# A state-space layer on eight cores: where the sums of states 12 to 14 stand on TensorE, and where VectorE gates the first token tile

## The chip, the cores and the metric

The kernel runs on all 8 cores of one Trainium2 chip as one program. Each core has the engines TensorE (PE in the profile, its weight loads apart as PEld), VectorE (DVE), ScalarE (ACT), GpSimd (POOL) and SyncE (SP, which issues most transfers). The cores don't talk to each other. The metric is the device time in microseconds (us) of the slowest core.

## The reference

The input is four sequences of 1024 tokens by 256 channels. Cut to what matters:

```python
xn = layernorm(x)
xc = silu(causal_conv4(xn) + conv_b)
delta = softplus(xc @ Wd.T + bd)
B = xc @ Wb.T; C = xc @ Wc.T               # 16 states each
A = -exp(log_a)
h[t] = exp(A * delta[t]) * h[t-1] + (delta[t] * xc[t]) * B[t]   # for each channel and state
y[t] = sum over the 16 states of h[t] * C[t]
gate = sigmoid(xn @ Wg.T + bg)
out = x + (y * gate) @ Wo.T + bo + (xn @ int4(kernel) + bias) + (xn @ a) @ b
```

## The kernel before

Each core has half of one sequence, T = 512 tokens (`MAIN`), and the other half in front of it as `PREFIX`, from which it makes only the state at its own start, `h0`. Channels lie on the 128 partitions in two halves (h = 0, 1); the tokens are cut into TT = 4 tiles of 128, and two tiles make a pair (PAIRS = 2, j = 0, 1). Everything is fp32. There is no scheduler: the order in each engine's queue is the order in which it is written, and an engine waits on counting semaphores.

The main loop goes over the 16 states n. For each state:

- ScalarE makes the decays (`exps`, L448). GpSimd makes u*B in token layout (`ub_tok`, L345), some of its tiles on ScalarE (L466), and multiplies the prefix's decays by u (L339).
- TensorE turns u*B into channel layout, one half at a time (`turn_ub`, L827), spreads B over the partitions for the prefix (`fill_b`, L799), turns the states `hist` that the scan made into token layout, one pair of tiles at a time (`turn_states`, L862), and adds the products of earlier states with C into the two PSUM banks of y (`sum_states`, L872, which turns them back while it accumulates).
- VectorE makes `h0` (`start_state`, L647) and scans each half (`scan`, L663).
- ScalarE multiplies the turned states by C, one pair at a time (`times_c`, L456), from PSUM into `hc_tok`, which has two slots.

State 15 (`LAST`) goes another way: it isn't turned. C of state 15 is spread over the partitions (`fill_c_last`, L799, then copied by ScalarE to `c_last`, L532), and GpSimd multiplies `hist` by it, one tile at a time (`hc_last`, L399). Its scans are cut in two pieces of 256 tokens for each half: the pieces of tokens 0 to 255 of both halves, then those of tokens 256 to 511 of both. GpSimd's tiles 0 and 1 wait for the first pieces, tiles 2 and 3 for the second. Then for each tile VectorE adds `hc_last` to y in PSUM (L741), and multiplies by the gate into `yg` (L743). The add waits for two things: the products of state 14 of its pair must have been added by TensorE (`summed`), and `hc_last` of its tile must be there. TensorE multiplies each tile of `yg` by Wo (`project_out`, L881, four records in the trace for each tile). VectorE adds the residual (L750) for tiles 0 and 1 together, then for tile 2, then for tile 3, and SyncE stores each of the three.

What feeds the first gated tile, besides `hc_last`, is this on TensorE behind the last turn of u*B: the sums of state 12, the turn of the states 14, the spread of C, the sums of 13 and of 14, then `project_out`.

Of the kernel before, what the change touches and what calls it, by code (L numbers as in the profile page):

```python
# [8 lines left out]
ACT = mybir.ActivationFunctionType  # L9
# [5 lines left out]
P = 128  # L15
# [6 lines left out]
def build_program(L, D, STATE, TAPS, RANK):  # L22
    nc = bass.Bass("TRN2", target_bir_lowering=False)
    HALVES = D // P
    T = L // 2
    TT = T // P
# [4 lines left out]
    SLOTS = 5  # L31
    HIST = 3
    TOKS = 3
    RING = 2
    PAIRS = TT // 2
    PT = T // PAIRS
# [3 lines left out]
    LAST = STATE - 1  # L40
# [15 lines left out]
    with ExitStack() as ctx:  # L56
        def sb(name, shape, dt=F32):
            return ctx.enter_context(nc.sbuf_tensor(name, shape, dt))

        def sem(name):  # L60
            return ctx.enter_context(nc.semaphore(name))
# [4 lines left out]
        ident = consts[:, 0:P]  # L66
# [34 lines left out]
        exps = sb("exps", [P, SLOTS, HALVES, 2, T])  # L101
        ub_tok = sb("ub_tok", [P, TOKS, TT, D])
        hist = sb("hist", [P, HIST, HALVES, T])
        h0 = sb("h0", [P, STATE, HALVES])
        hc_tok = sb("hc_tok", [P, 2, TT, D])
        c_last = sb("c_last", [P, T])
        hc_last = sb("hc_last", [P, HALVES, T])

# [31 lines left out]
        hT_ps = banks[:, 4:6].rearrange("p k (t d) -> p (k t) d", d=D)  # L140
# [5 lines left out]
        def ub_ps(i):  # L146
            return banks[:, 1 + i % RING]

# [55 lines left out]
        summed = sem("summed")  # L204
        gate_done = sem("gate_done")
        gate_ready = sem("gate_ready")
# [38 lines left out]
        def slot(n):  # L245
            return exps[:, n % SLOTS]

        def hist_slot(n):
            return hist[:, n % HIST]

        def ub_tok_slot(n):
            return ub_tok[:, n % TOKS]

        def tiles_of_act(n):

            return 2 if n == 1 else 0 if n % 4 == 1 else 1
# [31 lines left out]
        def _(pool):  # L288
# [52 lines left out]
            def times_b(n):  # L341
                if n - TOKS >= 1:
                    pool.wait_ge(ub_turned, HALVES * (n - TOKS))
                for tt in range(TT - tiles_of_act(n)):
                    ins = nc.gpsimd.tensor_scalar(ub_tok_slot(n)[:, tt], u_tok[:, tt], bc_tok[:, tt, n:n + 1], 0.0,  # L345
                                                  ALU.mult, ALU.add)
                ins.then_inc(ub_pool, 1)
# [56 lines left out]
        def _(act):  # L404
# [44 lines left out]
                                     scale=a_col[:, h, n:n + 1]).then_inc(exps_ready, 1)  # L449

            def times_c(n, j):
                if n >= 2:
                    act.wait_ge(summed, PAIRS * (n - 2) + j + 1)
                act.wait_ge(hist_turned, PAIRS * n + j + 1)
                for tt in (2 * j, 2 * j + 1):
                    ins = nc.scalar.activation(hc_tok[:, n % 2, tt], hT_ps[:, tt], ACT.Identity,  # L456
                                               scale=bc_tok[:, tt, STATE + n:STATE + n + 1])
                ins.then_inc(hc_ready, 1)

            def times_b_last(n):  # L460
                if tiles_of_act(n) == 0:
                    return
                if n - TOKS >= 1:
                    act.wait_ge(ub_turned, HALVES * (n - TOKS))
                for tt in range(TT - tiles_of_act(n), TT):
# [16 lines left out]
            for pad in range(PAD):  # L482
                ins = nc.scalar.copy(xn[:, MAIN, :, pad:pad + 1], past_ps[:, :, PAD - 1 - pad:PAD - pad])
# [43 lines left out]
            for n in range(1, STATE):  # L527

                times_c(n - 1, 0)
                if n == LAST:  # L530
                    act.wait_ge(c_last_done, 1)
                    nc.scalar.copy(c_last[:], b_ps).then_inc(c_last_ready, 1)  # L532
                times_c(n - 1, 1)
                if n + 3 < STATE:
                    for h in range(HALVES):
                        exponentials(n + 3, h)
                    times_b_last(n + 3)
                if n == 7:
                    act.wait_ge(linear_done, 1)
                    nc.scalar.copy(linear_sb[:], linear_ps).then_inc(linear_copied, 1)  # L540

        @block.vector
        def _(dve):
# [106 lines left out]
            def scan(n, h, j=0, parts=1):  # L650

                if n >= HIST:
                    dve.wait_ge(hist_turned, PAIRS * (n - HIST + 1))
                i = HALVES * n + h
                tok = slice(j * T // parts, (j + 1) * T // parts)
                if j == 0:
                    dve.wait_ge(h0_ready, i + 1)
                    dve.wait_ge(exps_ready, i + 1)
                    dve.wait_ge(ub_first, h + 1) if n == 0 else dve.wait_ge(ub_turned, i - HALVES + 1)
                else:  # L660
                    dve.wait_ge(scanned, HALVES * (n + j) + h - 1)
                start = hist_slot(n)[:, h, tok.start - 1:tok.start] if j > 0 else h0[:, n, h:h + 1]
                nc.vector.tensor_tensor_scan(hist_slot(n)[:, h, tok], slot(n)[:, h, MAIN, tok],  # L663
                                             ub_ps(i)[:, tok], start, ALU.mult, ALU.add).then_inc(scanned, 1)
# [58 lines left out]
            for n in range(1, STATE):  # L723
# [4 lines left out]
                for h in range(HALVES):  # L728
                    if n < LAST:
                        scan(n, h)  # L730
                    else:
                        scan(n, h, 0, PAIRS)
            for h in range(HALVES):
                scan(LAST, h, 1, PAIRS)
            dve.wait_ge(gate_ready, HALVES)
            for tt in range(TT):
                tok = slice(tt * P, (tt + 1) * P)
                sums = y_ps(tt // 2)[:, :, (tt % 2) * P:(tt % 2 + 1) * P]
                dve.wait_ge(summed, PAIRS * (LAST - 1) + tt // 2 + 1)
                dve.wait_ge(hc_last_ready, tt + 1)  # L740
                nc.vector.tensor_tensor(sums, hc_last[:, :, tok], sums, ALU.add).then_inc(last_added, 1)  # L741
                dve.wait_ge(last_added, tt + 1)
                nc.vector.scalar_tensor_tensor(out=yg[:, :, tok], in0=gate_t[:, :, tok], scalar=1.0, in1=sums,  # L743
                                               op0=ALU.add, op1=ALU.mult).then_inc(yg_ready, 1)
            dve.wait_ge(xb_ready, 1)
            first_tile = 0
            for n, tiles in enumerate(OUT_TILES):
# [9 lines left out]
        def _(pe):  # L757
# [50 lines left out]
            def fill_c_last():  # L808

                pe.wait_ge(h0_ready, HALVES * STATE)  # L810
                spread(b_ps, bc_tok, STATE + LAST).then_inc(c_last_done, 1)
# [8 lines left out]
            def turn_ub(n, h):  # L820
                i = HALVES * n + h
                pe.wait_ge(ub_pool, n)
                pe.wait_ge(ub_act, acts_up_to(n))

                pe.wait_ge(scanned, i - RING + 1)
                for tt in range(TT):
                    ins = nc.tensor.transpose(ub_ps(i)[:, tt * P:(tt + 1) * P],  # L827
                                              ub_tok_slot(n)[:, tt, h * P:(h + 1) * P], ident[:])
                ins.then_inc(ub_turned, 1)
# [26 lines left out]
            def turn_states(n):  # L856
                for j in range(PAIRS):

                    pe.wait_ge(u_tok_ready, j + 1) if n == 0 else pe.wait_ge(hc_ready, PAIRS * (n - 1) + j + 1)
                    for h in range(HALVES):  # L860
                        for tt in (2 * j, 2 * j + 1):
                            ins = nc.tensor.transpose(hT_ps[:, tt, h * P:(h + 1) * P],  # L862
                                                      hist_slot(n)[:, h, tt * P:(tt + 1) * P], ident[:])
                    ins.then_inc(hist_turned, 1)

            def sum_states(n, j):
                if n == 0:
                    pe.wait_ge(gate_ready, HALVES)
                pe.wait_ge(hc_ready, PAIRS * n + j + 1)
                for h in range(HALVES):  # L870
                    for t in range(2):
                        ins = nc.tensor.matmul(y_ps(j)[:, h, t * P:(t + 1) * P],  # L872
                                               hc_tok[:, n % 2, 2 * j + t, h * P:(h + 1) * P], ident[:],
                                               is_transpose=True,
                                               start=(n == 0 and h == 0 and t == 0),
                                               stop=(n == LAST - 1 and h == HALVES - 1 and t == 1))
                ins.then_inc(summed, 1)
# [26 lines left out]
            for h in range(HALVES):  # L904
                ins = nc.tensor.transpose(past_ps[:, h], xn_tok[:, PREFIX, 0, h * P:(h + 1) * P], ident[:])
# [59 lines left out]
            for h in range(HALVES):  # L965
                pe.wait_ge(scanned, HALVES * (LAST - 1) + h + 1)
                turn_ub(LAST, h)
            sum_states(LAST - 3, 0)
            sum_states(LAST - 3, 1)
            turn_states(LAST - 1)  # L970
            fill_c_last()
            for n in (LAST - 2, LAST - 1):
                for j in range(PAIRS):
                    sum_states(n, j)
            pe.wait_ge(wo_halved, 1)
# [43 lines left out]
```

## Time and profile before

| | us |
|---|---|
| median of 3 runs | 105.35 |
| lowest and highest of them | 105.11, 108.7 |
| the profiled execution's own time | 105.14 |
| span of its slowest core (core 5), first to last instruction | 103.3 |
| spans of its eight cores | 101.9 to 103.3 |
| busy on core 5: PE, PEld, DVE, ACT, POOL | 90.7, 70.0, 87.6, 81.9, 80.3 |

The device time is the span of the slowest core and what lies around it, here 1.8 us. All rows in the section below are of core 5. A busy PE includes matmuls that overlap in its pipeline, so the time that one takes of the engine is read from start to start.

### The profile page before, as it was taken

Reading aid. Unit: us, or ns where it says so; the run is one execution under the profiler, and the core shown is the slowest. Engines: PE = TensorE matmul, PEld = TensorE weight load, DVE = VectorE, ACT = ScalarE, POOL = GpSimd, SP = SyncE. Lnnn points to the kernel's source line nnn. Section 1 sums busy time; section 2 is a strip of 40 time slices with the busy share of each in tenths; the row PEclk is TensorE's granted clock in tenths of the full one; section 3 lists DMA queues with packets and bytes.
Section 4 is the critical chain, followed back from the end, with each engine's and each line's share of the span. In section 5 each row is a group of like instructions: output and inputs, shape, how many; then the busy total and the mean of one; then the engine's idle time right before and its main releaser. Section 6 shows DMA issues by size and latency. Waiting matters only on the chain.

```text
span 103.3 us, 2411 instructions; the slowest of 8 cores (101.9 to 103.3 us)
## 1 busy us (share of the span) xinstructions
PE 90.7 (88%) x588; PEld 70.0 (68%) x588; DVE 87.6 (85%) x162; ACT 81.9 (79%) x145; POOL 80.3 (78%) x111
## 2 busy tenths in 40 slices
PE   3994869989999999489889999999999998999790
PEld 1341536334899448269779999889999876888560
DVE  0247787999996999999999989999999989995771
ACT  0511995749999999999999999999999999948000
POOL 3032486883799999999999999999999999962800
PEclk9999999999976999999999999999999999999999
DMA  0969700000000000000000000000000000000005
GB/s 10 193 150 327 266 29 3 0 3 3 6 0 0 0 0 0 0 0 6 3 0 0 3 6 0 0 0 0 6 3 0 0 0 3 6 0 0 0 0 203
DMA packets 1948, 3.18 MB, mean 31 GB/s; under 512 B 256, under 2 KB 640, under 8 KB 1936
## 3 DMA queue, kind: packets, MB, share of 16 engines
q1 hardware_dynamic: 1488, 2.39, 8.6%
q10 hardware_dynamic: 448, 0.65, 2.3%
q8 instruction: 5, 0.08, 0.3%
q14 instruction: 7, 0.06, 0.2%
HBM read 2.51 MB, written 0.52 MB: 29 GB/s over the span
## 4 chain that ended last, share of the span: by engine, by line
PE 42%; POOL 21%; issue 14%; DMA 7%; ACT 6%; DVE 6%; ACTq 1%; POOLq 0%; DVEq 0%
PE banks L827 10%; PE banks L862 10%; PE banks L872 9%; POOL exps L339 9%; DMA consts_sb<-consts 7%; POOL ub_tok L345 7%; PE banks L799 4%; PE banks L881 4%; PE banks L850 3%; DVE banks L602 2%; POOL u L369 2%; POOL exps L334 2%; POOL q_val L376 2%; DVE acc L583 1%; ACTq L407 1%
## 5 line engine op out<-in xcount | busy, mean ns | idle before, releaser
L663 DVE TENSOR_TENSOR_SCAN hist<-exps,h,banks 128x512 f32<-128x512 f32 (+1 forms) x32 | 38.2, 1235 | 0.5 <-PE banks L827 0.3
L448 ACT ACTIVATE exps<-steps,a_col 128x1024 f32<-128x1024 f32 x32 | 35.7, 1200 | 0.0
L339 POOL TENSOR_TENSOR exps<-exps,u 128x1024 f32<-128x1024 f32 x13 | 30.7, 2365 | 0.3 <-ACT exps L448 0.2
L456 ACT ACTIVATE hc_tok<-banks,bc_tok 128x256 f32<-128x256 f32 x60 | 24.3, 532 | 1.9 <-PE banks L862 1.8
L345 POOL TENSOR_SCALAR ub_tok<-u_tok,bc_tok 128x256 f32<-128x256 f32 x47 | 21.6, 473 | 0.0
L647 DVE SCALAR_TENSOR_TENSOR exps<-exps,banks 128x512 f32<-128x512 f32 x32 | 20.6, 679 | 1.1 <-POOL exps L339 0.8
L827 PE MATMUL banks<-consts_sb,ub_tok 128*128 128x128 f32 x120 | 17.5, 276 | 2.8 <-POOL ub_tok L345 1.3
L827 PEld LDWEIGHTS banks<-consts_sb,ub_tok 128*128 128x128 f32 x120 | 13.0, 141 | 5.7 <-issue 5.5
L862 PE MATMUL banks<-consts_sb,hist 128*128 128x128 f32 x120 | 16.3, 274 | 0.3
L872 PE MATMUL banks<-consts_sb,hc_tok 128*128 128x128 f32 x120 | 15.6, 273 | 0.3 <-ACT hc_tok L456 0.3
L862 PEld LDWEIGHTS banks<-consts_sb,hist 128*128 128x128 f32 x120 | 13.5, 141 | 1.7 <-issue 0.9
L872 PEld LDWEIGHTS banks<-consts_sb,hc_tok 128*128 128x128 f32 x120 | 13.5, 141 | 0.5 <-issue 0.5
L799 PE MATMUL banks<-consts_sb,bp_tok 128*128 128x128 f32 x64 | 10.1, 283 | 1.0 <-DVE exps L647 0.9
L889 PE MATMUL banks<-warm 128*128 128x512 bf16 x28 | 8.3, 460 | 1.7 <-POOL warm L296 1.7
L799 PEld LDWEIGHTS banks<-consts_sb,bp_tok 128*128 128x128 f32 x64 | 7.6, 142 | 2.4 <-issue 2.4
L308 POOL TENSOR_TENSOR rstd<-var_eps,minus_half 128x2 f32<-128x2 f32 x4 | 2.8, 695 | 8.1 <-DVE neg_mean L571 8.1
L778 PE MATMUL banks<-xc,WdT 128*128 128x512 f32 x16 | 7.3, 601 | 0.5 <-ACT xc L436 0.4
L334 POOL TENSOR_TENSOR exps<-exps,u 128x512 f32<-128x512 f32 x6 | 7.7, 1300 | 0.0
L562 DVE BATCH_NORM_STATS2 stats<-x_tok 128x6 f32<-128x256 f32 x8 | 3.0, 417 | 5.3 <-DMA x_tok<-x 5.3
L466 ACT ACTIVATE ub_tok<-u_tok,bc_tok 128x256 f32<-128x256 f32 x13 | 7.1, 556 | 0.1
L889 PEld LDWEIGHTS banks<-warm 128*128 128x128 bf16 x28 | 3.1, 114 | 6.0 <-issue 4.2
L778 PEld LDWEIGHTS banks<-xc,WdT 128*128 128x128 f32 x16 | 2.9, 189 | 4.9 <-issue 4.8
(105 smaller groups left out, 119.6 us busy)
## 6 DMA issues: line engine op xcount, KB each, us to landing
x_tok<-x SPq DMA_DIRECT2D x2, 128.0 KB, 3.0
x_tok<-x ACTq DMA_DIRECT2D x2, 128.0 KB, 4.8
x_tok<-x SPq DMA_DIRECT2D x1, 256.0 KB, 6.4
kern_sb<-kern SPq DMA_DIRECT2D x1, 256.0 KB, 7.7
x_tok<-x ACTq DMA_DIRECT2D x1, 256.0 KB, 8.2
WdT<-wd_t SPq DMA_DIRECT2D x1, 256.0 KB, 8.2
WgT<-wg_t SPq DMA_DIRECT2D x1, 256.0 KB, 8.6
bias_sb<-bias SPq DMA_DIRECT2D x1, 256.0 KB, 8.8
```

The lines of the kernel that those rows point to most:

```text
L339: nc.gpsimd.tensor_tensor(eu, eu, u[:, PREFIX], ALU.mult).then_inc(eu_ready, HALVES)
L345: ins = nc.gpsimd.tensor_scalar(ub_tok_slot(n)[:, tt], u_tok[:, tt], bc_tok[:, tt, n:n + 1], 0.0, ALU.mult, ALU.add)
L448: nc.scalar.activation(slot(n)[:, h], steps[:, h], ACT.Exp, scale=a_col[:, h, n:n + 1]).then_inc(exps_ready, 1)
L456: ins = nc.scalar.activation(hc_tok[:, n % 2, tt], hT_ps[:, tt], ACT.Identity, scale=bc_tok[:, tt, STATE + n:STATE + n + 1])
L647: nc.vector.scalar_tensor_tensor(out=eu, in0=eu, scalar=1.0, in1=b_ps, op0=ALU.mult, op1=ALU.mult, accum_out=h0[:, n, h:h + 1]).then_inc(h ...
L663: nc.vector.tensor_tensor_scan(hist_slot(n)[:, h, tok], slot(n)[:, h, MAIN, tok], ub_ps(i)[:, tok], start, ALU.mult, ALU.add).then_inc(sca ...
L778: ins = nc.tensor.matmul(delta_ps(c, e), WdT[:, h, e * P:(e + 1) * P], xc[:, c, h], start=(h == 1), stop=(h == 0))
L799: ins = nc.tensor.transpose(to[:, tt * P:(tt + 1) * P], tok[:, tt, n:n + 1].broadcast_to([P, P]), ident[:])
L827: ins = nc.tensor.transpose(ub_ps(i)[:, tt * P:(tt + 1) * P], ub_tok_slot(n)[:, tt, h * P:(h + 1) * P], ident[:])
L862: ins = nc.tensor.transpose(hT_ps[:, tt, h * P:(h + 1) * P], hist_slot(n)[:, h, tt * P:(tt + 1) * P], ident[:])
L872: ins = nc.tensor.matmul(y_ps(j)[:, h, t * P:(t + 1) * P], hc_tok[:, n % 2, 2 * j + t, h * P:(h + 1) * P], ident[:], is_transpose=True, st ...
L889: nc.tensor.matmul(warm_ps, warm[:, 0:P], warm[:], start=True, stop=True)
```

## The change

Three edits. On TensorE the sums of state 12, which stood between the last turn of u*B (state 15) and the turn of state 14, stand behind the spread of C, ahead of those of states 13 and 14. `hc_tok` gets a third slot (4 KB in each partition), and `times_c` waits for the sums of three states before instead of two. On VectorE the add and the gate of tile 0 stand ahead of the last piece of the scans, that of half 1 and tokens 256 to 511; the wait for the gates moves ahead of the second pieces.

```diff
+    HCS = 3
-        hc_tok = sb("hc_tok", [P, 2, TT, D])
+        hc_tok = sb("hc_tok", [P, HCS, TT, D])
             def times_c(n, j):
-                if n >= 2:
-                    act.wait_ge(summed, PAIRS * (n - 2) + j + 1)
+                if n >= HCS:
+                    act.wait_ge(summed, PAIRS * (n - HCS) + j + 1)
...
-            for h in range(HALVES):
-                scan(LAST, h, 1, PAIRS)
-            dve.wait_ge(gate_ready, HALVES)
-            for tt in range(TT):
+
+            def gate(tt):
                 tok = slice(tt * P, (tt + 1) * P)
                 sums = y_ps(tt // 2)[:, :, (tt % 2) * P:(tt % 2 + 1) * P]
                 dve.wait_ge(summed, PAIRS * (LAST - 1) + tt // 2 + 1)
...
+            dve.wait_ge(gate_ready, HALVES)
+            scan(LAST, 0, 1, PAIRS)
+
+            gate(0)
+            scan(LAST, 1, 1, PAIRS)
+            for tt in range(1, TT):
+                gate(tt)
             dve.wait_ge(xb_ready, 1)
...
             for h in range(HALVES):
                 pe.wait_ge(scanned, HALVES * (LAST - 1) + h + 1)
                 turn_ub(LAST, h)
-            sum_states(LAST - 3, 0)
-            sum_states(LAST - 3, 1)
             turn_states(LAST - 1)
             fill_c_last()
-            for n in (LAST - 2, LAST - 1):
+            for n in (LAST - 3, LAST - 2, LAST - 1):
                 for j in range(PAIRS):
                     sum_states(n, j)
```

Seven lines more stand ahead of TensorE's part in the changed file, so L827, L862, L872 and L881 of before are L834, L869, L879 and L888 there.

TensorE before, from the second half of the last turn of u*B (`ub_tok`) on; `hist` is the turn of state 14, `bc_tok` the spread of C, `hc_tok` the sums.

```order
L827 MATMUL banks<-consts_sb,ub_tok 128x128 [waits scanned,ub_pool,ub_act]
L827 MATMUL banks<-consts_sb,ub_tok 128x128 x3
L872 MATMUL banks<-consts_sb,hc_tok 128x128 [waits hc_ready]
L872 MATMUL banks<-consts_sb,hc_tok 128x128 x3
L872 MATMUL banks<-consts_sb,hc_tok 128x128 [waits hc_ready]
L872 MATMUL banks<-consts_sb,hc_tok 128x128 x3
L862 MATMUL banks<-consts_sb,hist 128x128 [waits hc_ready]
L862 MATMUL banks<-consts_sb,hist 128x128 x3
L862 MATMUL banks<-consts_sb,hist 128x128 [waits hc_ready]
L862 MATMUL banks<-consts_sb,hist 128x128 x3
L799 MATMUL banks<-consts_sb,bc_tok 128x128 [waits h0_ready]
L799 MATMUL banks<-consts_sb,bc_tok 128x128 x3
```

The same place on TensorE in the changed kernel.

```order
L834 MATMUL banks<-consts_sb,ub_tok 128x128 [waits scanned,ub_pool,ub_act]
L834 MATMUL banks<-consts_sb,ub_tok 128x128 x3
L869 MATMUL banks<-consts_sb,hist 128x128 [waits hc_ready]
L869 MATMUL banks<-consts_sb,hist 128x128 x3
L869 MATMUL banks<-consts_sb,hist 128x128 [waits hc_ready]
L869 MATMUL banks<-consts_sb,hist 128x128 x3
L806 MATMUL banks<-consts_sb,bc_tok 128x128 [waits h0_ready]
L806 MATMUL banks<-consts_sb,bc_tok 128x128 x3
L879 MATMUL banks<-consts_sb,hc_tok 128x128 [waits hc_ready]
L879 MATMUL banks<-consts_sb,hc_tok 128x128 x3
```

Eight instructions of L872 moved from ahead of twelve others to behind them; 24 of them stand in a row now before `project_out`, where there were 16.

VectorE before, from the scans of state 15 to the second tile's gate.

```order
L663 SCALAR_TENSOR_TENSOR hist<-exps,h,banks 128x256 [waits hist_turned,h0_ready,exps_ready,ub_turned] x2
L663 SCALAR_TENSOR_TENSOR hist<-exps,hist,banks 128x256 [waits hist_turned,scanned] x2
L741 TENSOR_TENSOR banks<-hc_last,banks 128x2x128 [waits gate_ready,summed,hc_last_ready]
L743 SCALAR_TENSOR_TENSOR yg<-gate_t,banks 128x2x128 [waits last_added]
L741 TENSOR_TENSOR banks<-hc_last,banks 128x2x128 [waits summed,hc_last_ready]
L743 SCALAR_TENSOR_TENSOR yg<-gate_t,banks 128x2x128 [waits last_added]
```

The same place on VectorE in the changed kernel.

```order
L664 SCALAR_TENSOR_TENSOR hist<-exps,h,banks 128x256 [waits hist_turned,h0_ready,exps_ready,ub_turned] x2
L664 SCALAR_TENSOR_TENSOR hist<-exps,hist,banks 128x256 [waits gate_ready,hist_turned,scanned]
L740 TENSOR_TENSOR banks<-hc_last,banks 128x2x128 [waits summed,hc_last_ready]
L742 SCALAR_TENSOR_TENSOR yg<-gate_t,banks 128x2x128 [waits last_added]
L664 SCALAR_TENSOR_TENSOR hist<-exps,hist,banks 128x256 [waits hist_turned,scanned]
L740 TENSOR_TENSOR banks<-hc_last,banks 128x2x128 [waits summed,hc_last_ready]
L742 SCALAR_TENSOR_TENSOR yg<-gate_t,banks 128x2x128 [waits last_added]
```

One scan of 256 tokens stands between the first gate and the second add, behind the first add's two waits.

## Rows read from the trace of the kernel before

**Rows 1.** Waits from 86 us on: who waited for whom, us, times, longest.

```profile
POOL hc_last L399 <- ACT c_last L532: 3.0, 1, 3.0
ACT hc_tok L456 <- PE banks L862: 1.8, 1, 1.8
DVE banks L741 <- POOL hc_last L399: 1.3, 1, 1.3
```

**Rows 2.** The chain that ended last, in order of time: start, us, what.

```profile
91.87 0.87 PE banks L872 x8
92.75 0.45 PE banks L862 x4
...
93.28 0.83 ACT hc_tok L456 x2
...
94.15 0.59 ACT c_last L532
...
94.94 0.73 POOL hc_last L399
...
95.77 0.44 DVE banks L741
...
96.31 0.43 DVE yg L743
...
96.87 3.71 PE banks L881 x16
...
100.68 0.42 DVE xn_tok L750
```

**Rows 3.** Timeline of PE at the end: start, us, instructions [idle before].

```profile
91.25 0.63 PE L827 MATMUL banks<-consts_sb,ub_tok 128*128 128x128 f32 x4 [0.22 <-issue]
...
92.58 1.04 PE L862 MATMUL banks<-consts_sb,hist 128*128 128x128 f32 x8
93.46 0.60 PE L799 MATMUL banks<-consts_sb,bc_tok 128*128 128x128 f32 x4
93.89 1.47 PE L872 MATMUL banks<-consts_sb,hc_tok 128*128 128x128 f32 x12
95.62 0.63 PE L872 MATMUL banks<-consts_sb,hc_tok 128*128 128x128 f32 x4 [0.25 <-ACT hc_tok L456]
```

**Rows 4.** Timeline of ACT, the products of state 13 with C.

```profile
89.95 1.57 ACT L456 ACTIVATE hc_tok<-banks,bc_tok 128x256 f32<-128x256 f32 x4
```

**Rows 5.** Timeline of DVE at the end.

```profile
91.80 1.38 DVE L663 TENSOR_TENSOR_SCAN hist<-exps,h,banks 128x256 f32<-128x256 f32 x2
93.10 1.36 DVE L663 TENSOR_TENSOR_SCAN hist<-exps,hist,banks 128x256 f32<-128x256 f32 x2
...
96.64 0.42 DVE L741 TENSOR_TENSOR banks<-hc_last,banks 128x256 f32<-128x256 f32 x1
97.17 0.42 DVE L743 SCALAR_TENSOR_TENSOR yg<-gate_t,banks 128x256 f32<-128x256 f32 x1
...
98.90 0.42 DVE L743 SCALAR_TENSOR_TENSOR yg<-gate_t,banks 128x256 f32<-128x256 f32 x1
99.24 1.02 DVE L750 TENSOR_TENSOR xn_tok<-banks,xb 128x512 f32<-128x512 f32 x2
```

**Rows 6.** Timeline of POOL at the end.

```profile
94.94 2.78 POOL L399 TENSOR_TENSOR hc_last<-hist,c_last 128x256 f32<-128x256 f32 x4 [2.95 <-ACT c_last L532]
```

**Rows 7.** Busy time by stretch: PE, PEld, DVE, ACT, POOL, then granted clock, DMA.

```profile
30.00:32.00 2.00, 2.00 (x11) 2.00 (x12) 1.15 (x3) 2.00 (x3) 1.84 (x3) 0.50 0.00 0
...
96.00:101.20 5.20, 3.94 (x19) 2.72 (x17) 4.26 (x11) 0.00 (x0) 1.72 (x3) 1.00 0.07 25
```

**Rows 8.** Timeline of PE, two groups of transposes in the stretch with the low clock.

```profile
30.23 1.09 PE L799 MATMUL banks<-consts_sb,bc_tok 128*128 128x128 f32 x4
31.11 1.06 PE L815 MATMUL banks<-consts_sb,u 128*128 128x128 f32 x4
```

More of the change, by code:

```diff
@@ L451, in times_c @@
             def times_c(n, j):
-                if n >= 2:
-                    act.wait_ge(summed, PAIRS * (n - 2) + j + 1)
+                if n >= HCS:
+                    act.wait_ge(summed, PAIRS * (n - HCS) + j + 1)
                 act.wait_ge(hist_turned, PAIRS * n + j + 1)
                 for tt in (2 * j, 2 * j + 1):
-                    ins = nc.scalar.activation(hc_tok[:, n % 2, tt], hT_ps[:, tt], ACT.Identity,
+                    ins = nc.scalar.activation(hc_tok[:, n % HCS, tt], hT_ps[:, tt], ACT.Identity,
                                                scale=bc_tok[:, tt, STATE + n:STATE + n + 1])
@@ L872, in sum_states @@
                         ins = nc.tensor.matmul(y_ps(j)[:, h, t * P:(t + 1) * P],
-                                               hc_tok[:, n % 2, 2 * j + t, h * P:(h + 1) * P], ident[:],
+                                               hc_tok[:, n % HCS, 2 * j + t, h * P:(h + 1) * P], ident[:],
                                                is_transpose=True,
```

## The prediction, written before the run

> **What bounds the kernel now.** I read the waits of the last 17 us first, then the chain that ended last, then the timeline of each engine from 88 us on. In the waits the only long ones before the end are on ScalarE, GpSimd and VectorE, each for the one before it: ScalarE waits 1.8 us for the turn of state 14, GpSimd 3.0 us for `c_last`, VectorE 1.3 us for the first `hc_last` [rows 1]. The chain says the same in order [rows 2]: sums of state 12 on TensorE (0.87), first half of the turn of state 14 (0.45), two products with C (0.83), the copy of `c_last` (0.59), the first `hc_last` (0.73), add (0.44), gate (0.43), then all of `project_out` (3.71) and the last residual add. So up to the first gate the end is set by a chain through four engines, and behind it by TensorE: 16 records in 3.71 us are 0.93 for each tile, and it never waits, since a gate follows the one before in 0.86 (97.17 less 96.31 [rows 2, 5]), less than 0.93.
>
> The main loop, everything up to 88 us, isn't touched in effect. There TensorE's own order has the sums of state n-2 ahead of the turn of state n. So whoever has waited for the turn has waited for the sums too, and the wait that `times_c` loses was never the last one. I cost the third slot at nothing; the cover is that order, which the change breaks only at state 14, where the third slot is what makes it legal.
>
> **Part one, the sums of state 12 behind.** What it removes from the chain is 8 transposes, 0.87 us [rows 2]. The turn of state 14 can start at about 91.71 instead of 92.58 [rows 3] if its other input is there. It waits for the products of state 13, four instructions from 89.95 to 91.52 [rows 4], so they are in time, though with only 0.2 us to spare: less than 0.1 of delay is possible here. Everything behind shifts by 0.87: the products of 14 to 92.41, `c_last` to 93.28, the first `hc_last` to 94.07, its end to 94.80. The add started 0.10 after that end before (94.94 + 0.73 = 95.67, then 95.77 [rows 2]), so by this branch it starts at 94.90.
>
> But the add has a second wait, for the sums of state 14 of its pair, and they stand behind everything on TensorE. Before, TensorE ran from 91.25 to 95.36 without a pause: the turn of u*B, 8 sums, 8 turns, 4 spreads, then 12 sums in 1.47 from 93.89 [rows 3]. The edit changes the order of this work and not its amount. The same 36 instructions end at the same 95.36, at 0.11 us from start to start. That branch used to be 0.31 ahead of `hc_last` and is now the later one. With 0.10 for the hand-over (100.58, the end of `project_out`, to 100.68 for the last residual [rows 2]; 0.08 from the turn to ScalarE) the first add starts at 95.46, against 95.77. So of 0.87 that are removed, 0.31 reach the first add, and 0.56 are lost to a wait that took the place of the old one. Bounds: 0.87 if the sums were not last after all, and 0 if the hand-over from TensorE took 0.4.
>
> By the Trainium skill ("Perfetto Trace Analysis", the part on the Tensor Engine instruction) TensorE's end in a profile is an estimate, and the acknowledgement from PSUM and the semaphore come behind it. The hand-overs above already contain this; the rule is a reason to doubt the branch of 94.90, not to favour it.
>
> **Part two, the first gate ahead of the last scan piece.** Before, both second pieces ran in VectorE's idle time: 93.10 to 94.46, and then it waited for `hc_last` [rows 1, 5]. Now only one does. Behind it VectorE stands at the first add with its waits until 95.46, 1.7 us later, and the last scan piece is queued behind the add and the gate. It cost nothing where it stood, and is now in series between the first and the second gate; GpSimd's `hc_last` of tiles 2 and 3 waits for it too. What would have to be true for a gain is that the first add was being kept by the scans; it was kept by `hc_last`, with 1.3 us of idle in between. So this part brings nothing ahead.
>
> Its price, with T the start of the first add:
> - The gate starts at T+0.54 and ends at T+0.97, and `project_out` starts at T+1.10, as before (95.77, 96.31, 96.87 [rows 2]). Its first tile is done at T+2.03.
> - The scan starts where the second add did, T+0.87 (96.64), and takes 0.64 of the queue (1.36 for two with an end of 0.72, so 0.64 from start to start [rows 5]). The second add starts at T+1.51, the second gate 0.53 later at T+2.04, its end is T+2.46, and TensorE takes the tile 0.14 later at T+2.60. That is a pause of 0.57. The tile is done at T+3.53.
> - Tile 2 goes through GpSimd: the scan ends at T+1.59, `hc_last` starts at T+1.7 and takes 0.73 (four in 2.78, 0.68 from start to start [rows 6]), so the add starts at T+2.53 instead of the T+2.38 that VectorE alone would give. The gate ends at T+3.48, TensorE starts at T+3.62 and is done at T+4.55.
> - Tile 3: the add is at T+3.40, the gate's end at T+4.35, in time for T+4.55. The last tile is done at T+5.48.
>
> Before it was done at T+4.81 (96.87 + 3.71 = 100.58, less 95.77 [rows 2]). The price is 0.67. Bounds: 0.45, if the scan overlaps the gate more than an add does, and 0.9, if GpSimd's start behind the scan takes 0.3 rather than 0.1. What follows the last tile is as before: VectorE's first residual add starts 0.34 behind the last gate's start (98.90, 99.24 [rows 5]), at T+4.27, takes 0.68, and the second one is over at about T+5.3, ahead of the last at T+5.58. The stores keep their distances within 0.1.
>
> **The sum.** -0.31 + 0.67 = +0.36. Against the profiled execution's own 105.14 (span 103.3 and 1.8 around it) that gives 105.50 us. The median of the three runs is 105.35, 0.2 above that execution; I take 105.5, and leave the 0.2 to the range.
>
> **Rivals.**
> - *The removed work is worth its full length.* If the sums of state 14 reach the first add early enough (TensorE's records are packed, but their ends are modelled), T is 94.90 and the result is 105.14 - 0.87 + 0.67 = 104.9. Against it: 36 instructions can't end before 95.36 unless they run faster than 0.11 each, which they do nowhere in these rows. 0.12.
> - *Nothing moves.* The scan is hidden better than I think (0.45) and the sums come a little sooner; both effects cancel within 0.1: 105.1 to 105.2. This is also what would be seen if the gate of tile 0 were worth something to TensorE, which then has 0.6 us more for tile 0. 0.13.
> - *Slower by far: TensorE's clock falls at the end.* Place: `project_out`. It used to run without a pause at a granted clock of 1.00, behind a pause of 0.6 us; now it has a pause of 0.76 ahead (95.80, when the last sums end, to 96.56) and one of 0.57 after the first tile. At a granted 0.50, which this trace has at 30 to 32 us [rows 7], four transposes take 0.88 from start to start [rows 8] against 0.43 for four now (93.46 to 93.89 [rows 3]), so a tile would take 1.86 instead of 0.93. If the clock falls behind the first tile, three tiles cost 2.8 more: 108.3. If only for the last one, 106.4. It decides from the second tile of `project_out` on. Against it: the pause of 0.6 ahead of `project_out` now, and the one of 0.22 ahead of the last turn of u*B, come with a clock of 1.00 in the last stretch [rows 3, 7]. 0.04.
>
> The Trainium skill states that the slow clock is TensorE's resting state and that only activity lifts it ("TensorE: Matmul & The Clock Gate", What's actually happening). By that rule a stretch with more pauses is nearer to the fall, which is the last rival; the row of the last stretch shows 1.00 with one such pause.
>
> **How the numbers follow.** The forecast, both mechanisms as worked out, has 0.71 and covers 105.2 to 105.9 by its bounds (0.87 to 0 for the first part cut to what is likely, 0.45 to 0.9 for the second, and 0.2 for where the median lies). Full worth 0.12 (104.7 to 105.1), nothing moves 0.13, clock 0.04. A range of 104.8 to 106.1 leaves out the clock, the lower part of full worth and a little of the forecast. A measurement of this kernel tells about 2% from no change, that is 103.2 and 107.5. No case reaches 103.2: even with the full 0.87 and no price at all it is 104.3. So faster 0.01, the same 0.95, slower 0.04 from the clock.
>
> **What the changed profile would show.** The turn of state 14 starting right behind the turn of u*B, and ScalarE's wait for it 0.87 shorter. The first add's wait put down to TensorE (the sums of state 14, L879) and no longer to GpSimd. 24 sums in a row. A scan between the first gate and the second add, and GpSimd idle for about 1.7 us between its second and third `hc_last`. A pause of 0.5 to 0.6 in `project_out` behind its first tile, put down to VectorE's `yg`, and a smaller one behind the second. I am wrong if the first add is released by `hc_last`, if `project_out` runs in one piece, or if the loop before 88 us takes another time than before.

## The result and the profile after

| | before | changed |
|---|---|---|
| median, 23 runs each | 106.15 | 106.54 |
| lowest of them | 104.84 | 105.69 |
| profiled execution, own time | 105.14 | 106.54 |
| its slowest core's span | 103.3 | 104.7 |

The ratio of the changed kernel to the one before is 1.0075, 95% interval 1.0046 to 1.0103: slower by about 0.8 us, less than the 2% from which the prediction would call it slower. The medians hold also executions in which one die ran at a lower granted clock, which the ratio leaves out: 9 of the 23 of the changed kernel are such, and the other 14 have a median of 106.05. 106.54 lies outside the stated range (104.8 to 106.1), and the movement is about twice the forecast 0.36 (0.8 by the ratio).

The spans of the eight cores differ by more than the change is worth. I therefore read the change in a length that has almost no scatter. D is the time from the start of the second half of the last turn of u*B to the end of `project_out`, on TensorE. It is 9.31 to 9.33 on the eight cores of before and 9.94 to 9.96 on those of the changed kernel: 0.63 us more. T is the start of VectorE's first add, counted from the same start. The cores differ in when they come to this point: 89.5 to 92.0 us in the changed profile.

The end of the changed kernel on TensorE, core 6, the slowest: start, us, instructions [idle before]. It answers to [rows 3].

```profile
92.02 0.63 PE L834 MATMUL banks<-consts_sb,ub_tok 128*128 128x128 f32 x4 [0.23 <-issue]
92.48 1.04 PE L869 MATMUL banks<-consts_sb,hist 128*128 128x128 f32 x8
93.36 0.60 PE L806 MATMUL banks<-consts_sb,bc_tok 128*128 128x128 f32 x4
93.79 2.78 PE L879 MATMUL banks<-consts_sb,hc_tok 128*128 128x128 f32 x24
97.42 1.10 PE L888 MATMUL banks<-WoT,yg 128*128 128x256 f32 x4 [0.84 <-DVE yg L742]
98.93 3.05 PE L888 MATMUL banks<-WoT,yg 128*128 128x256 f32 x12 [0.41 <-DVE yg L742]
```

The turn of state 14 follows the turn of u*B at once, all 24 sums stand in a row, and `project_out`, one piece of 16 records before, is broken behind its first tile. VectorE and GpSimd on the same core, which answer to [rows 5, 6]:

```profile
93.87 0.72 DVE L664 TENSOR_TENSOR_SCAN hist<-exps,hist,banks 128x256 f32<-128x256 f32 x1
96.32 0.43 DVE L740 TENSOR_TENSOR banks<-hc_last,banks 128x256 f32<-128x256 f32 x1 [1.72 <-POOL hc_last L400]
96.85 0.42 DVE L742 SCALAR_TENSOR_TENSOR yg<-gate_t,banks 128x256 f32<-128x256 f32 x1
97.19 0.74 DVE L664 TENSOR_TENSOR_SCAN hist<-exps,hist,banks 128x256 f32<-128x256 f32 x1
97.85 0.41 DVE L740 TENSOR_TENSOR banks<-hc_last,banks 128x256 f32<-128x256 f32 x1
98.36 0.42 DVE L742 SCALAR_TENSOR_TENSOR yg<-gate_t,banks 128x256 f32<-128x256 f32 x1
98.90 0.43 DVE L740 TENSOR_TENSOR banks<-hc_last,banks 128x256 f32<-128x256 f32 x1
```

```profile
94.84 1.41 POOL L400 TENSOR_TENSOR hc_last<-hist,c_last 128x256 f32<-128x256 f32 x2 [2.08 <-ACT c_last L533]
98.08 1.41 POOL L400 TENSOR_TENSOR hc_last<-hist,c_last 128x256 f32<-128x256 f32 x2 [1.82 <-DVE hist L664]
```

VectorE stands for 1.72 us with a ready scan queued behind its first add, and the scan then runs in series, at 97.19. GpSimd, which made its four products without a pause, now stops for 1.82 us for that scan. The waits of this kernel, to be set beside [rows 1]:

```profile
...
POOL hc_last L400 <- ACT c_last L533: 2.1, 1, 2.1
POOL hc_last L400 <- DVE hist L664: 1.8, 1, 1.8
DVE banks L740 <- POOL hc_last L400: 1.7, 1, 1.7
PE banks L888 <- DVE yg L742: 1.2, 2, 0.8
...
ACT hc_tok L457 <- PE banks L869: 0.9, 1, 0.9
```

ScalarE's wait for the turn of state 14 is halved, 1.8 to 0.9, which is the 0.87 that the edit took from the chain. The third row has to be read with care. The first product of GpSimd had ended by 95.6 (94.84 and about 0.7), 0.7 us ahead of the add. Two things can have made the profile name GpSimd, and the runs don't separate them: its wait stands second in the queue, and the second product happens to end at 96.25, just ahead of the add. What the add waited for are the sums of state 14. The 20th of the 24 sums, the last of the first pair, ends at 96.13: 93.79, plus 19 steps of 0.109, plus 0.27. The pair order and the swapped waits below confirm this.

The granted clock at the end, same columns as [rows 7]:

```profile
93.00:102.50 9.50, 7.73 (x49) 6.05 (x47) 6.81 (x15) 2.17 (x5) 2.82 (x4) 1.00 0.02 9
```

It is 1.00, with both pauses in it.

### The profile page after: what moved, and what is told of

It reads as the page before. It is cut to its first block, busy times and chain, and to the rows that moved or that the text cites. A ratio compares the mean times of both kernels' runs of the same rounds, so it can differ in the third digit from the quotient of the medians.

```text
span 104.7 us, 2409 instructions; the slowest of 8 cores (102.3 to 104.7 us)
## 1 busy us (share of the span) xinstructions
PE 92.1 (88%) x588; PEld 69.7 (67%) x588; DVE 87.7 (84%) x162; ACT 81.9 (78%) x145; POOL 80.4 (77%) x111
## 4 chain that ended last, share of the span: by engine, by line
PE 39%; issue 12%; ACT 12%; DVE 11%; POOL 10%; DMA 9%; ACTq 2%; DVEq 0%; POOLq 0%
PE banks L834 11%; PE banks L869 10%; DMA x_tok<-x 9%; PE banks L879 8%; ACT exps L449 5%; PE banks L806 4%; POOL exps L340 4%; POOL ub_tok L346 3%; PE banks L857 3%; DVE hist L664 3%; PE banks L888 3%; DVE acc L584 2%; DVE banks L603 2%; ACT hc_tok L457 2%; ACTq L408 1%
## 5 line engine op out<-in xcount | busy, mean ns | idle before, releaser
L449 ACT ACTIVATE exps<-steps,a_col 128x1024 f32<-128x1024 f32 x32 | 36.5, 1245 | 0.0
L457 ACT ACTIVATE hc_tok<-banks,bc_tok 128x256 f32<-128x256 f32 x60 | 25.2, 586 | 1.0 <-PE banks L869 0.9
L834 PE MATMUL banks<-consts_sb,ub_tok 128*128 128x128 f32 x120 | 17.6, 276 | 2.9 <-issue 1.1
L834 PEld LDWEIGHTS banks<-consts_sb,ub_tok 128*128 128x128 f32 x120 | 13.1, 141 | 5.8 <-issue 5.7
L869 PE MATMUL banks<-consts_sb,hist 128*128 128x128 f32 x120 | 16.4, 274 | 0.4
L879 PE MATMUL banks<-consts_sb,hc_tok 128*128 128x128 f32 x120 | 15.2, 273 | 0.0
L869 PEld LDWEIGHTS banks<-consts_sb,hist 128*128 128x128 f32 x120 | 13.5, 141 | 1.8 <-issue 1.2
L879 PEld LDWEIGHTS banks<-consts_sb,hc_tok 128*128 128x128 f32 x120 | 13.5, 141 | 0.0
L896 PE MATMUL banks<-warm 128*128 128x512 bf16 x28 | 9.3, 501 | 1.7 <-POOL warm L297 1.7
L467 ACT ACTIVATE ub_tok<-u_tok,bc_tok 128x256 f32<-128x256 f32 x13 | 7.6, 595 | 0.1
```

Source lines behind the costliest of these rows:

```text
L449: nc.scalar.activation(slot(n)[:, h], steps[:, h], ACT.Exp, scale=a_col[:, h, n:n + 1]).then_inc(exps_ready, 1)
L457: ins = nc.scalar.activation(hc_tok[:, n % HCS, tt], hT_ps[:, tt], ACT.Identity, scale=bc_tok[:, tt, STATE + n:STATE + n + 1])
L869: ins = nc.tensor.transpose(hT_ps[:, tt, h * P:(h + 1) * P], hist_slot(n)[:, h, tt * P:(tt + 1) * P], ident[:])
L879: ins = nc.tensor.matmul(y_ps(j)[:, h, t * P:(t + 1) * P], hc_tok[:, n % HCS, 2 * j + t, h * P:(h + 1) * P], ident[:], is_transpose=True, ...
L896: nc.tensor.matmul(warm_ps, warm[:, 0:P], warm[:], start=True, stop=True)
```

## The experiments

Ten runs of eight kernels; the pair order ran three times. Each edit is given against the kernel it is derived from. D, T and the end are from the profile of each, in us, on a core with the clock at its upper level (2.4 GHz, a granted 1.00) all through the end.

| | T | end of project_out behind the first add | D | ratio to before (95%) |
|---|---|---|---|---|
| before | 4.52 | 4.80 | 9.32 | |
| changed | 4.30 | 5.65 | 9.95 | 1.0075 (1.0046 to 1.0103) |
| part one alone | 4.30 | 4.80 | 9.10 | 0.9978 (0.9938 to 1.0017) |
| part two alone | 4.52 | 5.66 | 10.18 | 1.0071 (1.0041 to 1.0101) |
| pair order of the sums | 3.66 | 4.80 | 8.46 | 1.0009 (0.9977 to 1.0042) |
| changed, two gates first | 4.30 | 6.52 | 10.82 | 1.0181 (1.0119 to 1.0243) |
| changed, waits swapped | 4.23 | 5.72 | 9.95 | 1.0054 (0.9991 to 1.0117) |
| pair order, late scan | 3.66 | 5.65 | 9.31 | 0.9991 (0.9931 to 1.0051) |
| pair order, C first | 3.78 | 4.80 | 8.58 | 0.9974 (0.9926 to 1.0022) |
| pair order, again | 3.66 | 4.80 | 8.46 | 0.9940 (0.9882 to 0.9997) |
| third slot alone | 4.52 | 4.80 | 9.32 | 1.0023 (0.9979 to 1.0066) |
| pair order, third time | 3.66 | 4.80 | 8.45 | 0.9951 (0.9905 to 0.9998) |

**Part one alone.** The changed kernel with VectorE's end as before:

```diff
-            scan(LAST, 0, 1, PAIRS)
-            gate(0)
-            scan(LAST, 1, 1, PAIRS)
-            for tt in range(1, TT):
+            for h in range(HALVES):
+                scan(LAST, h, 1, PAIRS)
+            for tt in range(TT):
                 gate(tt)
```

> Part one alone: the sums of state 12 behind the spread of C and the third slot; VectorE in the order of before. Measured by D, from the start of the second half of the last turn of u*B to the end of project_out on TensorE: 9.33 us before, 9.96 in the changed kernel. Theory (the wait for the sums of state 14 takes the place of the wait for hc_last): the first add comes 0.22 earlier than before and nothing is put behind it, so D is 9.1, a ratio of 0.998. Rival (the new order on TensorE or the third slot costs something in the loop): above 1.000 at an unchanged or shorter D.

D is 9.10 and the ratio 0.9978. The edit on TensorE is worth 0.22 us: a gain, too small for the time to show. `project_out` is one piece again, core 4 (duration in ns at the least, median and most, then first and last start):

```profile
L886 PE MATMUL banks<-WoT,yg x16: 379/380/455, 97.4 to 100.7; 128*128 128x256 f32 x16
```

**Part two alone.** The changed kernel with before's order on TensorE and two slots:

```diff
-    HCS = 3
+    HCS = 2
+            sum_states(LAST - 3, 0)
+            sum_states(LAST - 3, 1)
             turn_states(LAST - 1)
             fill_c_last()
-            for n in (LAST - 3, LAST - 2, LAST - 1):
+            for n in (LAST - 2, LAST - 1):
```

> Part two alone: the first gate ahead of the last scan piece; TensorE and slots as before. Theory (the scan stands in series on VectorE, and GpSimd's third product behind it): the first add is at its old place, project_out pauses behind tile 0 and tile 1 and ends 5.66 instead of 4.81 us behind the first add. D 10.2, ratio 1.008. Rival (half of the loss of the changed kernel comes from elsewhere, the loop or the level of the runs): ratio 1.003 to 1.005.

D is 10.18, the ratio 1.0071. The first add is at its old place, and `project_out` breaks as in the changed kernel, core 0 (its first four records start at 95.67):

```profile
97.18 3.05 PE L888 MATMUL banks<-WoT,yg 128*128 128x256 f32 x12 [0.41 <-DVE yg L742]
```

VectorE's edit costs 0.86 us by itself, and the two parts add up: -0.22 and +0.86 are +0.64, against 0.63 measured with both.

**The pair order of the sums.** Part one alone, and the sums of one pair of tiles for all three states before those of the other:

```diff
-            for n in (LAST - 3, LAST - 2, LAST - 1):
-                for j in range(PAIRS):
+            for j in range(PAIRS):
+                for n in (LAST - 3, LAST - 2, LAST - 1):
                     sum_states(n, j)
...
-                dve.wait_ge(summed, PAIRS * (LAST - 1) + tt // 2 + 1)
+                dve.wait_ge(summed, PAIRS * (LAST - 3) + 3 * (tt // 2 + 1))
```

> Part one with the sums in another order: those of states 12, 13, 14 of the first pair of tiles, then those of the second pair; VectorE in the order of before, its waits for the sums counted accordingly. Theory: the first pair's sums are there 0.87 us earlier than in the changed kernel, hc_last is the last input again, and the first add comes 0.87 ahead of before. D 8.5, ratio 0.992. Rival (the sums were not what held the add; something else behind the turn does): the first add as in part one alone, ratio 0.998.

T falls to 3.66, 0.86 less than before. Nothing but the order of 24 sums, and the count in the wait for them, differs from part one alone. So the sums did hold the add there, and one product of GpSimd is enough for it. Here the add follows the first product (92.52 and about 0.73) by 0.1 us; core 0:

```profile
92.52 2.80 POOL L400 TENSOR_TENSOR hc_last<-hist,c_last 128x256 f32<-128x256 f32 x4 [2.07 <-ACT c_last L533]
```

```profile
93.36 0.43 DVE L740 TENSOR_TENSOR banks<-hc_last,banks 128x256 f32<-128x256 f32 x1 [0.45 <-POOL hc_last L400]
```

The time, though, came out at 1.0009, and its interval shuts 0.992 out. It was measured twice more (below).

**Two gates first.** The changed kernel with the scan behind the second gate:

```diff
             gate(0)
+            gate(1)
             scan(LAST, 1, 1, PAIRS)
-            for tt in range(1, TT):
+            for tt in range(2, TT):
```

> The changed kernel with the gates of tiles 0 and 1 both ahead of the last scan piece. Theory: no pause behind tile 0, but the scan, GpSimd's third product, add and gate now follow each other after both, so TensorE waits about 1.7 us ahead of tile 2, and project_out ends 6.5 us behind the first add instead of 5.66. D 10.8, ratio 1.014 to before. Rival (only VectorE's occupancy counts, wherever the scan stands): the same as the changed kernel, 1.006.

D is 10.82 and the end is 6.52 behind the first add, as worked out. The ratio, 1.0181 from five executions, lies above the expected 1.014, but 1.014 is inside its interval. So it isn't VectorE's 0.64 of occupancy that counts but the chain that the scan opens: scan, GpSimd's third product, add, gate. TensorE, core 7:

```profile
97.11 1.97 PE L889 MATMUL banks<-WoT,yg 128*128 128x256 f32 x8 [0.84 <-DVE yg L742]
100.56 1.97 PE L889 MATMUL banks<-WoT,yg 128*128 128x256 f32 x8 [1.48 <-DVE yg L742]
```

No pause behind tile 0, one of 1.48 ahead of tile 2. The granted clock from 93 us on, same columns as [rows 7], is 1.00 with this pause in it:

```profile
93.00:103.00 10.00, 7.20 (x46) 5.74 (x44) 6.49 (x15) 2.04 (x5) 2.83 (x4) 1.00 0.02 7
```

**The waits swapped.** The changed kernel with these two lines exchanged:

```diff
+                dve.wait_ge(hc_last_ready, tt + 1)
                 dve.wait_ge(summed, PAIRS * (LAST - 1) + tt // 2 + 1)
-                dve.wait_ge(hc_last_ready, tt + 1)
```

> The changed kernel with the two waits ahead of VectorE's add in the other order: hc_last first, the sums of state 14 second. Theory (the sums arrive last, and the wait that stands behind theirs in the queue adds a step after they arrive): the first add starts 0.07 us earlier, 4.23 behind the start of the last turn's second half instead of 4.30; D 9.88. Rival (hc_last arrives last; the sums had been there): the first add stays at 4.30 or comes later. The time can't tell these; the trace does. Ratio to before 1.006.

The first add is at 4.23, and the profile now names the sums, on core 0:

```profile
94.42 0.43 DVE L740 TENSOR_TENSOR banks<-hc_last,banks 128x256 f32<-128x256 f32 x1 [1.66 <-PE banks L879]
...
97.08 0.43 DVE L740 TENSOR_TENSOR banks<-hc_last,banks 128x256 f32<-128x256 f32 x1 [0.19 <-POOL hc_last L400]
```

The kernel kept the same D, 9.95 and not the 9.88 I expected: the third add waits for GpSimd, and from the start of the product that it needs to the add are 0.90 (96.18 to 97.08), against 0.82 in the changed kernel (98.08 to 98.90). The step that the swap takes from the first add comes back at the third.

**Pair order with the late scan.** The changed kernel with the two edits of the pair order:

> The pair order of the sums (states 12, 13, 14 of the first pair, then of the second) with the changed kernel's VectorE order, the last scan piece behind the first gate. Theory: the two effects add up, the first add at 3.66 as in the run with pair order, project_out's end 5.66 behind it: D 9.3, ratio 1.000. Rival (with an earlier first add the scan would be worth its place): D below 9.0.

T 3.66, end 5.65 behind it, D 9.31, ratio 0.9991: the two effects add up, and the late scan costs the same 0.85 with an earlier first add. VectorE's part gives away all that a good order on TensorE brings.

**Pair order, C first.**

```diff
-            turn_states(LAST - 1)
             fill_c_last()
+            turn_states(LAST - 1)
...
+                if n == LAST:
+                    act.wait_ge(c_last_done, 1)
+                    nc.scalar.copy(c_last[:], b_ps).then_inc(c_last_ready, 1)
                 times_c(n - 1, 0)
-                if n == LAST:
-                    act.wait_ge(c_last_done, 1)
-                    nc.scalar.copy(c_last[:], b_ps).then_inc(c_last_ready, 1)
```

> The pair order of the sums, VectorE in the order of before, and in addition C of state 15 first: TensorE spreads it ahead of the turn of state 14, ScalarE copies it ahead of the products of state 14. Theory: GpSimd's first product starts when the first scan pieces are done, the sums become the last input of the first add again, at 3.42 behind the start of the last turn's second half; D 8.2, ratio 0.990. Rival (the tail's gain doesn't reach the time, as the ratio of the pair order alone, 1.0009 at a D 0.86 shorter, could be read): ratio 0.998 or more.

My number was wrong: D is 8.58, longer than the pair order's 8.46. I had the spread of C start with the turn of state 14's old place; but it overwrites the bank of B and waits for VectorE's last use of it. On core 0:

```profile
90.66 0.62 PE L804 MATMUL banks<-consts_sb,bc_tok 128*128 128x128 f32 x4 [0.18 <-DVE exps L648]
```

It starts 0.81 behind the last turn's start instead of 0.46, and holds up the turn of state 14 and all sums by 0.35. That is nearly the whole difference between the expected first add at 3.42 and the measured 3.78. Behind the turn, that wait is hidden.

**The pair order again, the third slot alone, and the pair order a third time.** The second of these is the kernel before with three slots and `times_c` waiting three states back.

> The kernel with the pair order of the sums and VectorE in the order of before, a second time. Its D was 8.46, 0.86 shorter than before, its ratio 1.0009 (0.9977 to 1.0042). If the tail counts in full and the first ratio was scatter, it comes out at 0.992 now; if the time is lost again in front of the tail, at 1.000.

> The kernel before with the third slot of hc_tok and its later wait alone. Theory (whoever has waited for the turn of a state has waited for the sums two states back): D 9.32 as before, 57.5 us from the first scan to the last turn's second half as before, ratio 1.000. Rival (ScalarE gets ahead in the loop, or the moved buffers cost something): another time of the loop, ratio off 1.000 by more than its interval.

> The pair order of the sums with VectorE in the order of before, a third time, for its time alone: the two ratios so far are 1.0009 and 0.994 at the same D, 8.46. The median core of an execution has been 0.8 us shorter than that of before both times, the slowest core not always. Theory (the slowest core's lag comes from the first 35 us and is scatter): the median core again 0.8 us shorter, ratio between 0.990 and 0.998. Rival (this kernel makes one core lag more): median core 0.8 shorter and a ratio of 1.000 again.

The third slot is worth nothing, D 9.32 and ratio 1.0023 with 1 inside the interval. From the first scan to the last turn's second half core 0 took 57.44 us before (32.95 to 90.39), 57.50 in the changed kernel (32.25 to 89.75), and core 2 of the third slot alone 57.44 (32.76 to 90.20). In the twelve profiles together, before and changed included, 78 of the 88 cores whose clock was at its upper level behind it took 57.4 to 57.8 us for it, and ten took 56.2 to 56.3, two of them in the kernel before; what makes those ten shorter stays open.

The pair order's ratios were 0.9940 and 0.9951 the second and third time. What the first one hid can be seen in the spans. The median core of an execution, over the executions that the ratio uses, was 101.90, 102.10 and 101.93 for this kernel, against 102.68, 102.90 and 102.60 for before, measured beside it: 0.78, 0.80 and 0.67 shorter, close to the 0.86 in D. The slowest core lay 1.8 (103.70), 1.05 (103.15) and 1.1 us (103.05) above the median one. For before it was 0.9. In the first profile of this kernel core 6 made its first scan at 34.46 and core 0 at 32.18, and 57.66 and 57.52 us later both were at the last turn. So the lag of a slow core arises ahead of the loop; over the twelve profiles the first scan comes anywhere from 32.0 to 37.6. Why the lag was larger in the first measurement than in the others stays open. Two of three ratios have their interval just below 1, and the first does not; the mean of the three is 0.9967. So this version is most likely faster than before, by 0.3 to 0.8 per cent, and by more than that faster than the changed kernel.

## Why the prediction was wrong, and where it held

**The level and its range: wrong.** The step that failed is *"I take 105.5, and leave the 0.2 to the range"*: the level was placed by one execution (105.14) and the median of three runs, and 0.2 was the whole allowance for where the median lies. Over 23 runs each the two kernels' medians are 106.15 and 106.54. Of the 1.04 between 105.5 and 106.54, 0.49 lie between 106.54 and the 106.05 given beside it with the result; the range had no term for that, though one of the three runs of before had come out at 108.7. Another 0.27 are the two effects, 0.63 instead of 0.36. The last 0.28 are the level of 105.14 itself: before's median over the executions that the ratios use was 105.40, 105.46 and 105.20 beside the experiments. In the profiled execution the slowest core lay only 0.6 above the median one (103.3 and 102.7), where 0.9 is usual for before. The two effects at their measured size would have stayed inside the range (105.14 + 0.63 = 105.77), and 106.05 does too, by 0.05; it is the level that left it.

**The sign and the two mechanisms: held.** Each part does alone what was worked out, and their sum is the whole. The forecast was slower by 0.36; D says 0.63 and the ratio 0.75% of 105.4, 0.8, with 0.5 to 1.1 by its interval. Both sizes missed the same way, so nothing cancelled. The sizes of two terms failed:

- *"-0.31", the gain of part one.* It is -0.22. The step was the hand-over from the sums to the add, which I took as 0.10 from places with one wait. This add has two, and the one for the sums stands first: when it is met, VectorE's queue still has to pass the second. Swapping them gives 0.07 back (4.30 to 4.23), a gain of 0.29, within 0.02 of the forecast. The swap shows that the order counts; the passing of the second wait is my reading of it.
- *"0.67", the price of part two.* It is 0.85 (4.80 to 5.65 behind the first add), inside the bounds of 0.45 to 0.9. I took a tile of `project_out` as a quarter of 3.71, 0.93. Of that length some is the end of the last matmul, which is paid once: 4 records take 1.10 and 8 take 1.97, so a tile is 0.87 and the end 0.23. Then, with T as the start of the first add, tile 1, ready at T+2.61, meets a pause of 0.64 (not 0.57), and tile 2, ready at T+3.68 (not 3.62), one of 0.20 (not 0.09): together 0.84. The second pause doesn't stand in the rows by itself, but the last 12 records take 3.05 where three tiles in one piece would take 2.84. Tile 2 is ready 0.06 later than forecast because GpSimd's third product starts 1.76 behind the first add instead of 1.70. From there on it is 3.68 + 1.97 = 5.65, against 5.48 in the prediction. A pause behind a pipelined engine is undercounted when the engine's step is taken too long.

**The wait that took the place of the old one: held.** Of 0.87 taken from the chain 0.22 reach the first add. I said that the profile would put this wait down to TensorE, and that I was wrong if `hc_last` released the first add; the profile does put it down to GpSimd. The pair order and the swapped waits show that it is TensorE, so this sign was read off a name that could mislead.

**"The third slot at nothing": held**, by the loop's 57.5 us and by the slot alone.

**The rivals.** Full worth of the removed work (T at 3.66) is what the pair order gives, and the change itself doesn't. "Nothing moves" is out: the interval of the ratio begins at 1.0046. The clock stayed at 1.00 through pauses of 0.84 and 0.41 us, and from 93 to 103 us through the one of 1.48 us in the kernel with two gates first. Beside that rival stood the Trainium skill's rule that the slow clock is the resting state and that activity lifts it ("TensorE: Matmul & The Clock Gate", What's actually happening). No run here puts it to the test, as no pause in this stretch brought the slow clock back. The other rule of the Trainium skill is that TensorE's ends in a profile are estimates, with acknowledgement and semaphore behind them ("Perfetto Trace Analysis", the part on the Tensor Engine instruction). The trace agrees: from the modelled end at 96.13 to the add are 0.19 us, of which the swapped waits explain 0.07.

## What to carry to other kernels

When work is moved off a chain, count what the last consumer waits for on every queue: moved work that stays ahead of another of its inputs gives back most of what it frees, and sorting it by which consumer needs it first (here by pair of tiles) gives all of it. An instruction placed early in an in-order queue to be ready sooner blocks everything behind it until its inputs come; put work with met inputs ahead of it, above all if other engines wait for that work. Where cores differ by more than an edit is worth, measure the edit in a stretch between two fixed instructions in the trace.

## What I had not expected of the hardware

The order of two waits ahead of one instruction shows: here the input that came last was passed on sooner when its wait stood last. The swap moved the first add by 0.07 us (4.30 to 4.23) and cost the third 0.08 (0.82 to 0.90 behind its product's start). The end of the kernel is otherwise exact: on the cores with the clock at its upper level D agrees within 0.02 us in every profile but one (0.04 with C first), and over three profiles of the same kernel (8.45 to 8.47), while the cores of the changed profile come to that stretch up to 2.5 us apart.
